# Graph attention with residual and layer norm: the batch loop written out, the order of the adj load and the store, and the split of the last pass's weights

### What is the reference?

```python
# x (8, 2048, 256), adj (8, 2048, 2048), 8 heads of 32, all float32
q, k, v = (split_heads(x @ W.T) for W in (Wq, Wk, Wv))
scores = einsum('bhqd,bhkd->bhqk', q, k) / sqrt(32) + log(adj + 1e-06)[:, None]
attn = softmax(scores, axis=-1)
out = merge_heads(einsum('bhqk,bhkd->bhqd', attn, v)) @ Wo.T + bo
return layernorm(x + out)            # over the last axis, eps 1e-5
```

### Which lines change?

The loop over the middle batches becomes Python code that writes out all eight. In the second pass of a chunk, SyncE issues the adj piece of the last block ahead of the store of the chunk before; the load of the residual into y, which waits for that store, moves to block 6 of the next pass. In the last batch, from block 110 of 128 on, VectorE multiplies tiles 2 and 3 of every block and GpSimd tiles 0 and 1; the semaphore counts follow.

```diff
--- before.py
+++ after.py
@@ -57,6 +57,7 @@
 PROJ_AT = ((0, 13), (0, 15), (1, 1), (1, 3))
 NORM_AT = (8, 10, 12, 14)
 LEAD = 16
+BOTH_FROM = (NPASS - 2) * 2 * NW + 14
 NCH = B * NC
 PIECES = KT // 2
 EPS_CH = 12
...
@@ -71,13 +72,24 @@
     return j, s, w
 
 
-def on_vector(i, x):
-    return i % 2 == 1 and x >= 2
+def on_vector(b, i, x):
+
+    return x >= 2 and (i % 2 == 1 or b == B - 1 and i >= BOTH_FROM)
+
+
+def vector_tiles(b, i):
+
+    both = max(0, (i + 1) // 2 - BOTH_FROM // 2) if b == B - 1 else 0
+    return NBLK * b + 2 * (i // 2) + 2 * both
+
+
+def scalar_tiles(b, i):
+    return 4 * (NBLK * b + i) - vector_tiles(b, i)
 
 
 def exp_place(i, x):
 
-    return 6 - x if i % 2 else x + 1
+    return 2 - x if i % 2 else x + 1
 
 
 def max_unit(j, u, last):
...
@@ -310,12 +322,10 @@
             for n in range(NCH):
                 body(n)
 
-        def attention_batches(engine, body):
-
-            body(0, True, False)
-            with engine.Fori(1, B - 1) as b:
-                body(b, False, False)
-            body(B - 1, False, True)
+        def attention_batches(body):
+
+            for b in range(B):
+                body(b, b == 0, b == B - 1)
 
         def chunk_rows(n):
             return bass.ds(n * QC, QC)
...
@@ -325,10 +335,9 @@
             kind, k = item[0], item[1]
             if kind == "s":
                 i, x = k, item[2]
-                half = NBLK // 2 * b + i // 2
-                if on_vector(i, x):
-                    return mul_a, LEAD + 2 * half + x - 1
-                return exp_b, 6 * half + exp_place(i, x)
+                if on_vector(b, i, x):
+                    return mul_a, LEAD + vector_tiles(b, i) + x - 1
+                return exp_b, scalar_tiles(b, i) + exp_place(i, x)
             return y_done, LEAD + (NC * b + k) * QT + item[2] + 1
 
 
...
@@ -480,6 +489,10 @@
                     row = (2 * s + h) * HD
                     sp.dma_start(rden[row:row + HD, g], rscr[s, h:h + 1].to_broadcast([HD, QC])
                                  ).then_inc(rden_in[s], 16)
+
+            def load_residual(C):
+                sp.wait_ge(out_done, LEAD + 16 * C)
+                sp.dma_start(y[:, :, :].rearrange("p t d -> p (t d)"), xb_rows[bass.ds(C * P, P), :]).then_inc(xres_in, 16)
 
             def attend_batch(b, first, last):
                 V0 = NBLK * b
...
@@ -513,18 +526,16 @@
                             rcp_out(*before, 1)
                         if u == 5 and before:
                             rden_load(*before, 1)
-                        if g == 1 and u == 15:
-                            if not (first and c == 0):
-                                store(b, c - 1)
-                            sp.wait_ge(out_done, LEAD + 16 * (NC * b + c))
-                            sp.dma_start(y[:, :, :].rearrange("p t d -> p (t d)"), xb_rows[bass.ds((NC * b + c) * P, P), :]
-                                         ).then_inc(xres_in, 16)
+                        if g == 0 and u == 6 and before:
+                            load_residual(NC * b + c - 1)
                         if step % 4 == 3:
                             piece = step // 4 + 2
                             cc, k = c + 1 + piece // (KT // 2), piece % (KT // 2)
                             if not (last and cc >= NC):
                                 sp.wait_ge(adjt_cp, (NC * b + c + 1) * KT + 2 * piece - 2)
                                 load_adj(NC * b + cc, k)
+                        if g == 1 and u == 15 and not (first and c == 0):
+                            store(b, c - 1)
                         if u in (MAX_AT + 2, MAX_AT + 3) and j in (NPASS - 3, NPASS - 2) and not last:
                             if u == MAX_AT + 2:
                                 sp.wait_ge(max_mm, MAXP * (NPASS * b + j + 2))
...
@@ -536,10 +547,11 @@
                         if u == MAX_AT + 2:
                             rden_load(b, j, 0)
 
-            attention_batches(sp, attend_batch)
+            attention_batches(attend_batch)
             raw_out(B - 1, NPASS - 1, 1)
             rcp_out(B - 1, NPASS - 1, 1)
             rden_load(B - 1, NPASS - 1, 1)
+            load_residual(NC * B - 1)
             store(B - 1, NC - 1)
             sp.wait_ge(out_done, LEAD + 16 * B * NC)
 
...
@@ -690,8 +702,8 @@
                             for x in range(4):
                                 if x == 0:
                                     pe.wait_ge(mul_b, LEAD + V + 1)
-                                if x == 2 and i % 2 == 1:
-                                    pe.wait_ge(mul_a, LEAD + NBLK * b + i + 1)
+                                if x == 2 and on_vector(b, i, x):
+                                    pe.wait_ge(mul_a, LEAD + vector_tiles(b, i) + 2)
                                 h = x % 2
                                 mm = nc.tensor.matmul(pvd[h * 64:h * 64 + VW, :],
                                                       vmain[:, g, 2 * w + x // 2, 2 * s + h, :], pw[:, i % RB, x, :],
...
@@ -740,14 +752,13 @@
 
             def exponent(item, bank, b):
                 i, x = item[1], item[2]
-                half = NBLK // 2 * b + i // 2
-                if on_vector(i, x):
-                    act.wait_ge(st_a, 2 * half + x - 1)
+                if on_vector(b, i, x):
+                    act.wait_ge(st_a, vector_tiles(b, i) + x - 1)
                     nc.scalar.activation(bank, bank, ACT.Exp, scale=SCALE).then_inc(exp_a, 1)
                 else:
                     if x == i % 2:
                         act.wait_ge(pv_done, NBLK * b + i + 1)
-                    act.wait_ge(st_b, 6 * half + exp_place(i, x))
+                    act.wait_ge(st_b, scalar_tiles(b, i) + exp_place(i, x))
                     nc.scalar.activation(pw[:, i % RB, x, :], bank, ACT.Exp, scale=SCALE).then_inc(exp_b, 1)
 
             def normalize(b, c, t):
...
@@ -829,7 +840,7 @@
                 if g == 0 and s == 0:
                     dve.wait_ge(adjt_cp, (NC * b + c) * KT + 2 * w + 2)
                 dve.wait_ge(pv_done, NBLK * b + i + 1)
-                dve.wait_ge(exp_a, NBLK * b + i + x - 2)
+                dve.wait_ge(exp_a, vector_tiles(b, i) + x - 1)
                 nc.vector.tensor_tensor(pw[:, i % RB, x, :], bank, adjT[:, c % 2, 2 * w + 1, :], ALU.mult
                                         ).then_inc(mul_a, 1)
 
...
@@ -922,7 +933,7 @@
             dve.wait_ge(xb_done, NCH)
             dve.wait_ge(v_ps, LEAD + NCH)
             for item in prologue_ring_items():
-                if on_vector(item[1], item[2]):
+                if on_vector(0, item[1], item[2]):
                     weights_a(0, item[1], item[2], ps[:, prologue_ring()[item], :])
 
             def attend_batch(b, first, last):
...
@@ -945,9 +956,9 @@
                     kt = adj_turn(j, u, last)
                     if kt:
                         turn_adj(b, *kt)
-                    a, x = (i + LB + 1, 2) if i % 2 == 0 else (i + LB, 3)
-                    if not (last and a >= NBLK):
-                        weights_a(b, a, x, ps[:, banks[("s", a, x)], :])
+                    for item in block_items(i, first, last):
+                        if item[0] == "s" and on_vector(b, item[1], item[2]):
+                            weights_a(b, item[1], item[2], ps[:, banks[item], :])
                     for item in extra:
                         aggregate(b, *item[1:])
                     if has_max_t(j, u, last):
...
@@ -989,16 +1000,15 @@
                 j, s, w = block_of(i)
                 c, g = divmod(j, HG)
                 slot = pw[:, i % RB]
-                half = NBLK // 2 * b + i // 2
                 if g == 0 and s == 0:
                     pool.wait_ge(adjt_cp, (NC * b + c) * KT + 2 * w + 2)
-                if i % 2 == 0:
-                    pool.wait_ge(exp_b, 6 * half + 4)
+                if not on_vector(b, i, 2):
+                    pool.wait_ge(exp_b, scalar_tiles(b, i) + 4)
                     both = slot.rearrange("p (k h) q -> p k h q", k=2)
                     nc.gpsimd.tensor_tensor(both, both, adjT[:, c % 2, 2 * w:2 * w + 2, :].unsqueeze(2)
                                             .to_broadcast([P, 2, 2, QC]), ALU.mult).then_inc(mul_b, 1)
                 else:
-                    pool.wait_ge(exp_b, 6 * half + 6)
+                    pool.wait_ge(exp_b, scalar_tiles(b, i) + 2)
                     nc.gpsimd.tensor_tensor(slot[:, 0:2], slot[:, 0:2],
                                             adjT[:, c % 2, 2 * w, :].unsqueeze(1).to_broadcast([P, 2, QC]), ALU.mult
                                             ).then_inc(mul_b, 1)
```

More of the change, by code:

```diff
@@ L642, in score @@
                                           qst[:, j % 2, h, :], start=True, stop=True)
-                mm.then_inc(st_a if on_vector(i, x) else st_b, 1)
+                mm.then_inc(st_a if on_vector(b, i, x) else st_b, 1)
             def ring_item(item, bank, b):
@@ L704, in attend_batch @@
                         ring_run(item, held, banks, b)
```

(8 more changed lines are left out.)

### What did one profiled run look like?

How to read it: one execution, slowest core, us unless ns; L and a number is a source line. 1 busy time by engine, 2 the same in 40 slices (tenths; PEclk the granted TensorE clock), 3 DMA queues, 4 the chain that set the end, 5 groups by cost and what they waited for, 6 DMA issues and landing times.

```text
span 4126.1 us, 95631 instructions
## 1 busy us (share of the span) xinstructions
PE 4007.0 (97%) x31504; PEld 1313.3 (32%) x31504; DVE 3629.3 (88%) x3619; ACT 2611.0 (63%) x4805; POOL 3709.7 (90%) x1259
## 2 busy tenths in 40 slices
PE   9999999999999999999999999999999999999997
PEld 5553222323332333223332333323222233322232
DVE  5678999999998999989998999989998899999992
ACT  3335666666666666666666666656666666666664
POOL 3127999999998999989998999989999999999997
PEclk9999999999999999999999999999999999999999
DMA  7996333543344333443345333543345433553320
GB/s 269 279 291 160 62 68 80 115 76 61 70 109 94 70 71 80 98 83 71 70 87 113 71 68 68 104 91 70 65 82 114 75 61 70 112 99 66 69 47 25
DMA packets 1434852, 395.48 MB, mean 96 GB/s; under 512 B 1281616, under 2 KB 1397456, under 8 KB 1434320
## 3 DMA queue, kind: packets, MB, share of 16 engines
q1 hardware_dynamic: 1434320, 388.87, 43.2%
HBM read 286.39 MB, written 84.41 MB: 90 GB/s over the span
## 4 chain that ended last, share of the span: by engine, by line
POOL 44%; PE 31%; issue 21%; SPq 1%; DMA 1%; DVE 1%; ACT 1%; POOLq 0%; ACTq 0%; DVEq 0%
POOL pw L998 25%; POOL pw L1002 16%; PE ps L696 13%; PE ps L641 7%; PE ps L595 6%; PE ps L579 4%; POOL attnT L1011 2%; POOL rstd L1031 1%; DMA adjT<-in_x 1%; PE ps L570 1%; PE ps L656 1%; SPq L386 1%; ACT pw L751 1%; DVE mpart L852 0%; SPq L354 0%
## 5 line engine op out<-in xcount | busy, mean ns | idle before, releaser
L852 DVE TENSOR_REDUCE mpart<-ps 128x4 f32<-128x2048 f32 x1024 | 2341.6, 2287 | 249.1 <-PE ps L595 222.2
L751 ACT ACTIVATE pw<-ps 128x512 f32<-128x512 f32 x3072 | 1665.6, 595 | 1239.9 <-PE ps L641 1239.8
L998 POOL TENSOR_TENSOR pw<-pw,adjT 128x2048 f32<-128x2048 f32 x512 | 2330.1, 4551 | 125.6 <-ACT pw L751 124.4
L696 PE MATMUL ps<-pw,vmain 128*33 128x512 f32 x8192 | 1946.5, 596 | 36.2 <-POOL pw L998 32.6
L1002 POOL TENSOR_TENSOR pw<-pw,adjT 128x1024 f32<-128x1024 f32 x512 | 1218.4, 2380 | 20.7 <-ACT pw L751 20.7
L641 PE MATMUL ps<-qst,kmain 98*64 98x512 f16 x8192 | 1182.2, 388 | 36.9 <-ACT pw L751 19.9
L595 PE MATMUL ps<-knat,qnat 32*128 32x512 f16 x12288 | 851.1, 379 | 2.0 <-DVE mpart L852 1.5
L833 DVE TENSOR_TENSOR pw<-ps,adjT 128x512 f32<-128x512 f32 x1024 | 681.1, 665 | 72.6 <-ACT ps L746 72.6
L696 PEld LDWEIGHTS ps<-pw,vmain 128*33 128x33 f32 x8192 | 463.4, 111 | 864.4 <-issue 664.5
L641 PEld LDWEIGHTS ps<-qst,kmain 98*64 98x64 f16 x8192 | 377.3, 109 | 992.4 <-issue 674.6
L746 ACT ACTIVATE ps<-ps 128x512 f32<-128x512 f32 x1024 | 621.0, 606 | 0.6 <-PE ps L641 0.6
(11 more groups left out here) (39 smaller groups left out, 804.8 us busy)
## 6 DMA issues: line engine op xcount, KB each, us to landing
adj_nat<-in_adj SPq DMA_DIRECT2D x2048, 64.0 KB, 2.3
qk_parts<-adjT SPq DMA_DIRECT2D x64, 512.0 KB, 4.4
qst<-qk_parts SPq DMA_DIRECT2D x192, 128.0 KB, 2.7
kmain<-qk_parts SPq DMA_DIRECT2D x192, 128.0 KB, 3.1
adjT<-in_x SPq DMA_DIRECT2D x32, 512.0 KB, 7.0
v_rows<-pw SPq DMA_DIRECT2D x32, 512.0 KB, 5.5
xb_rows<-pw SPq DMA_DIRECT2D x32, 512.0 KB, 6.2
knat<-qk_parts SPq DMA_DIRECT2D x32, 512.0 KB, 4.4
```

What stands on the lines that cost most here:

```text
L696: mm = nc.tensor.matmul(pvd[h * 64:h * 64 + VW, :], vmain[:, g, 2 * w + x // 2, 2 * s + h, :], pw[:, i % RB, x, :], start=(w == 0 and x < ...
L751: nc.scalar.activation(pw[:, i % RB, x, :], bank, ACT.Exp, scale=SCALE).then_inc(exp_b, 1)
L852: nc.vector.tensor_reduce(mpart[:, k % 2, :, t, kc], banks, AX_X, ALU.max).then_inc(max_red, 1)
L998: nc.gpsimd.tensor_tensor(both, both, adjT[:, c % 2, 2 * w:2 * w + 2, :].unsqueeze(2) .to_broadcast([P, 2, 2, QC]), ALU.mult).then_inc(mul ...
```

### How long did it take before?

| | |
|---|---|
| median of 3 runs | 4121.33 us (4119.46 to 4128.03) |
| profiled execution | 4127.91 us, its span 4126.1 us |
| TensorE (PE) busy | 4007.0 us, 97% |
| GpSimd (POOL) busy | 3709.7 us, 90% |
| VectorE (DVE) busy | 3629.3 us, 88% |
| ScalarE (ACT) busy | 2611.0 us, 63% |
| granted TensorE clock, mean | 0.99 |
| chain that ended last | POOL 44%, PE 31%, issue 21% |

### Did it help?

Run time went down by 1.5%.

The changed kernel takes 4061.2 us (median of 4 runs, 4058.11 to 4064.75), before 4123.6 us beside it: ratio 0.9849, 95% interval 0.9832 to 0.9866. That is 62 us less, more than the 41 us forecast, and 5 us under the low end of the range.

What follows compares the result with a forecast made beforehand. The prediction took TensorE to bound the kernel outside its first and last stretch. Turns, adj load, slow matmuls and last pass summed to 4121 - 13 - 17 - 6 - 5 = 4080 us, range 4066 to 4098.

Steps and rivals of the forecast that it cites:

- What bounds the kernel: Outside the first and last stretch TensorE bounds the kernel; its standing still lies where one batch passes to the next.
- The rival by which the written-out code stalls for instructions inside the batches: In 48 passes formerly looped, engines stall 1.5 us per pass: 72 us, ending at 4152 us; slower given 0.03.
- The loop's turns: At the loop's entry and five turns TensorE waited six times, 14.2 us; written out, 13 us should go.
- The late adj piece: At seven batch starts ScalarE, then TensorE, waits for adj; reordering the queue takes off all 17 us.
- the third: Behind gaps at batch boundaries the first matmuls take longer, 1.5 us in one stretch; 6 us counted for all.
- The last pass: Over the new split's 18 blocks GpSimd falls to 2.38 us, TensorE sets the pace: 7 us at most, 5 counted.
- The three-bank ring: In the last pass it might hold TensorE up a little, making the split's gain 5 us instead of 7.

### Why the prediction named the right causes and still came out 19 us high

The kernel got 62 us faster (4123.6 to 4061.2 us). The main cause is that TensorE no longer stands still where one batch passes to the next: without the new split of the last pass the changed kernel took 4068.8 us against 4121 to 4125 of before, so 52 to 56 us of the gain are there, and 7.6 us are the split's. The prediction had 36 and 5 us.

What bounds the kernel: right. Inside a batch each half pass (eight blocks) took the same time before and after to 0.2 us (27.7 to 29.9 us); the boundaries and the end moved. The rival by which the written-out code stalls for instructions inside the batches did not come: TensorE's issue waits fell to a single one of 1.4 us, and executed instructions fell from 95,631 to 80,532.

The loop's turns, six gaps of TensorE laid to the loop's entry and its five turns, of which 13 us should go: the cause was right, the reading of one gap wrong. The 1.4 us gap lies in the first batch and is still there; the other five, 12.8 us, are gone. With the loop alone written out the kernel took 4077.2 us, 44 us less. This is more than the turns' own waits because the slow matmuls behind them went too, and because the DMA queue lost its turn as well: ScalarE's waits for adj fell from 36.4 to 20.3 us in that kernel. The Trainium skill, page "Runtime: NRT & Kernel Launch", section "Instruction fetch mechanics", says that a taken branch whose target is not among the pages already fetched makes the engine wait until that page is loaded. This trace agrees as far as it shows: 2.0 to 3.3 us on TensorE at each of five turns, none once the code is straight.

The late adj piece, where all 17 us of waits were to go because the new order lets the queue reach the kmain loads 5 to 7 us sooner: the waits went, but not by the order alone. ScalarE's waits for adj fell to 3.7 us, and TensorE's for ScalarE from 19.9 to 3.1 us. Where the first loop turn had been, the kmain loads came 6.4 us sooner, counted from TensorE's first block behind that place; with the order alone changed and the loop kept they came 3.7 us sooner, ScalarE still waited 15.6 us for adj, and the kernel took 4100.9 us, 20 us less. After the loop is written out the order brings the 8 us between 4077.2 us and the 4068.8 us of the changed kernel without the new split. The prediction credited the adj load ahead of the store and the late residual alike; the late residual alone is enough. In the changed kernel with the store ahead of adj again the time was 4059.9 us, no slower; with the residual again behind the store it was 4063.9 us, 2.7 us slower, where undoing both costs 8 us.

The failed step is the third, "After each gap the first matmuls also take longer; one stretch showed some 1.5 us of that. I count 6 us for all boundaries." It is the term that was mis-sized: 6 us over seven boundaries is less than the one stretch had shown, and five of the seven have two gaps. In the trace of before 30.0 us of gaps at twelve places cost 57.0 us, counted by how much the pairs of blocks around them fell behind their steady 6.93 us: 27 us beside the gaps, not 6. (That execution took 4127.9 us, so the usual figure is a few us less.) The granted clock was 0.50 to 0.81 in the 3 us behind the eleven gaps of 1.79 to 3.31 us, and 1.00 behind the one of 1.70 us. At the lower level, 1.2 GHz, twelve matmuls took 1.46 us instead of 0.83. A kernel that repeated 36 matmuls at the seven places where TensorE waited for adj kept the clock at 1.00 at five of them, and took 4117.9 us against 4121.2 us with 16 us more work. So the low clock behind a gap is shown, and that a filled gap avoids it. Its price shows where two gaps are alike: in the kernel with the loop kept and the queue reordered, two loop turns had gaps of 2.57 and 2.62 us, the clock was 1.00 behind the first and 0.50 behind the second, and the pair of blocks behind took 7.00 and 10.06 us. How the 27 us divide in all is not settled. Beyond the gap about 0.2 us stays at that turn with full clock, and about 1.0 us behind each of the seven adj waits that met full clock in all traces; an estimate from these is some 8 us that are not the clock and 19 us that are. The kernel with the filled waits gained less than this leads one to expect. The Trainium skill, page "TensorE: Matmul & The Clock Gate", section "HAM oscillation — how this bites in real kernels", tells of a kernel whose waits for DMA send TensorE back to half clock again and again, so that each wait costs the work behind it too. The rows of this case agree in that; the waits told of there are some 3 to 5 us long, and here the clock fell behind gaps from 1.79 us on.

The last pass, 5 us and at most 7 from a split that spares GpSimd work over 18 blocks: right in kind, small in size, and not spread as forecast. The two half passes before the last took the same to 0.1 us (28.1 and 26.2 us); the last one went from 29.5 to 21.6 us, and undoing the split alone cost 7.6 us. TensorE had waited 6.3 us for GpSimd in the last 96 us before the final copy, and in the changed kernel it waited 0.4 us there. The three-bank ring held little up: TensorE's waits for ScalarE in the last 121 us of the changed kernel are 2.8 us.

### What carries over to other kernels?

When TensorE is the bound and it stands still for some 2 us or more again and again, price the gap by how much the work around it falls behind its steady period, not by the idle figure: here 30 us of idle time cost 57. A DMA that has to wait for another DMA's landing held up everything behind it on the same issuing engine (92.2 us in 31 waits in the kernel before); move it to where the landing is long past, before touching the order of the rest. The loop's turn was paid on the engine that issues the DMAs too, and the late queue showed up as a second gap of TensorE, 3.09 us long, some thirty microseconds behind the first of 3.31 us.

### What did the runs show of the hardware?

The length of a gap alone did not decide on the clock. With the loop kept and the queue reordered, TensorE's granted clock behind the turns was 1.00 behind a gap of 2.57 us, 0.50 behind one of 2.62 us and 0.71 behind one of 2.27 us (the clock is the column before the last two):

```profile
1736.10:1739.10 3.00, 2.94 (x28) 1.14 (x30) 2.04 (x2) 2.26 (x5) 1.14 (x2) 1.00 0.85 219
2674.00:2677.00 3.00, 2.97 (x20) 0.89 (x22) 1.15 (x2) 1.08 (x2) 1.01 (x1) 0.50 0.53 118
3143.50:3146.50 3.00, 2.93 (x24) 1.19 (x26) 2.16 (x2) 1.98 (x4) 1.45 (x1) 0.71 0.40 65
```

This may be part of the spread between runs, which no run here isolates: 32 runs of before ranged over 4115.6 to 4131.1 us, with a mean granted clock of 0.992 in the fastest and 0.988 in the slowest, though one of 4126.1 us also had 0.992; the changed kernel's four ranged over 4058.1 to 4064.8 us.
